# The second half of query tile 3 is projected two periods sooner

### What does this kernel compute?

```
q = (h @ Wq.T)...transpose(0, 2, 1, 3)
q = x * cos + rotate_half(x) * sin         # the same for k
logits = einsum('bhqd,bhkd->bhqk', q, repeat(k)) * scale
attn = softmax(where(causal, logits, min))
out = einsum('bhqk,bhkd->bhqd', attn, repeat(v))
```

### Which lines change?

One line. In period -1 both steps of tile 11 (22 and 23) are projected; before, they stood in periods 0 and 1. Period 0 then has no step, period 1 has step 24 alone, and from period 2 on the list is as before.

```diff
 def steps_before(n):
 
-    return max(BEFORE, min(24 + 2 * n if n < 0 else 22 + n + n // 2, 2 * len(TILES)))
+    return max(BEFORE, min(24 + 2 * n if n <= 0 else max(24, 22 + n + n // 2), 2 * len(TILES)))
```

### Where does the old version spend its time?

One profiled execution on the slowest core, in us unless ns is written; L12 is line 12 of the kernel. 1 busy time (PEld: TensorE's weight loads), 2 busy tenths in 40 slices (PEclk: granted clock), 3 DMA queues, 4 the chain that ended last, 5 costly groups with the idle time before them and its releaser, 6 DMA issues.

```text
span 442.0 us, 12341 instructions
## 1 busy us (share of the span) xinstructions
PE 424.9 (96%) x4513; PEld 308.0 (70%) x4513; DVE 356.1 (81%) x997; ACT 349.5 (79%) x643; POOL 340.1 (77%) x304
## 2 busy tenths in 40 slices
PE   8989999899999999999999999999999999999995
PEld 4556767687777787787888787887777445554554
DVE  5978798788888889889888988997976767646486
ACT  5688999889899899889989988999857476844351
POOL 5678999997699987569999986994423788485792
PEclk9999999999999999999999999999999999999998
DMA  8465435556232684524258331339110000000001
GB/s 290 157 205 196 131 75 163 146 172 183 59 120 50 192 192 126 162 50 123 67 173 191 112 108 36 111 93 207 38 25 1 1 1 3 0 1 0 25 24 50
DMA packets 57020, 44.86 MB, mean 102 GB/s; under 512 B 35768, under 2 KB 48512, under 8 KB 56960
## 3 DMA queue, kind: packets, MB, share of 16 engines
q1 hardware_dynamic: 56352, 43.41, 35.5%
q10 hardware_dynamic: 608, 0.66, 0.4%
HBM read 23.93 MB, written 11.54 MB: 80 GB/s over the span
## 4 chain that ended last, share of the span: by engine, by line
PE 70%; POOL 12%; DVE 5%; issue 4%; DMA 3%; ACT 3%; SPq 2%; DVEq 0%; ACTq 0%; POOLq 0%
PE ps L576 11%; PE ps L491 10%; PE ps L493 10%; PE ps L492 10%; PE ps L557 5%; PE ps L559 5%; PE ps L852 3%; PE ps L822 3%; PE ps L600 3%; PE ps L604 3%; PE ps L602 3%; POOL raw L1735 2%; POOL rot L1735 2%; POOL rot L1754 2%; POOL on_l L1759 2%
## 5 line engine op out<-in xcount | busy, mean ns | idle before, releaser
L1405 DVE SCALAR_TENSOR_TENSOR pl<-ps,ph 128x512 f16<-128x512 f32 (+1 forms) x128 | 105.1, 821 | 22.1 <-ACT ph L1040 18.6
L1033 ACT ACTIVATE prob<-prob,least 128x512 f32<-128x512 f32 (+3 forms) x256 | 122.5, 554 | 0.0
L1397 DVE CUSTOM_DVE_ANT_0 prob<-ps,causal 128x512 f32<-128x512 f32 (+3 forms) x256 | 117.5, 484 | 5.1 <-PE ps L559 3.9
L1040 ACT ACTIVATE ph<-ps 128x512 f16<-128x512 f32 (+1 forms) x128 | 86.8, 700 | 20.2 <-PE ps L576 17.9
L576 PE MATMUL ps<-ident,prob 128*128 128x128 f32 x640 | 81.7, 274 | 0.7 <-DVE pl L1405 0.6
L557 PE MATMUL ps<-kT_h,qT 128*128 128x512 f16 (+3 forms) x256 | 76.1, 300 | 3.7 <-DVE least L1397 2.7
L576 PEld LDWEIGHTS ps<-ident,prob 128*128 128x128 f32 x640 | 68.9, 141 | 1.9 <-DVE pl L1405 1.3
L559 PE MATMUL ps<-kT_l,qT 128*128 128x512 f16 (+3 forms) x256 | 69.7, 299 | 0.0
L600 PE MATMUL ps<-vh,ph 128*128 128x65 f16 x640 | 64.9, 194 | 0.4 <-DVE pl L1405 0.4
L602 PE MATMUL ps<-vl,ph 128*128 128x64 f16 x640 | 64.9, 193 | 0.0
L604 PE MATMUL ps<-vh,pl 128*128 128x65 f16 x640 | 64.8, 193 | 0.0
(11 more groups left out here) (239 smaller groups left out, 978.0 us busy)
## 6 DMA issues: line engine op xcount, KB each, us to landing
spill<-rot SPq DMA_DIRECT2D x20, 512.0 KB, 3.3
wst<-chunks SPq DMA_DIRECT2D x30, 256.0 KB, 4.1
qT<-spill SPq DMA_DIRECT2D x15, 512.0 KB, 3.4
kT_h<-spill SPq DMA_DIRECT2D x6, 256.0 KB, 3.7
xs<-x SPq DMA_DIRECT2D x2, 512.0 KB, 5.6
oT<-wmod SPq DMA_DIRECT2D x2, 512.0 KB, 8.7
raw<-chunks SPq DMA_DIRECT2D x4, 256.0 KB, 4.5
out<-xs SPq DMA_DIRECT2D x4, 256.0 KB, 2.1
```

The lines of the kernel that those rows point to most:

```text
L1033: act.activation(prob[:, m % 2, c], prob[:, m % 2, c], ACT.Exp, bias=least[:, m % 2, qt:qt + 1], scale=-1.0).then_inc(exp_done, 1)
L1397: ins = dve.tensor_tensor_reduce(prob[:, m % 2, at:at + w], ps[:, bank, off:off + w], causal[:, S - w:S], -1.0 / HD ** 0.5, 3.0e38, ALU.ad ...
L1405: dve.scalar_tensor_tensor(out=pl[:, m % 2, c], in0=ps[:, PT_BANK:PT_BANK + 3, :].rearrange("p a b -> p (a b)")[:, c], scalar=PROB_SCALE, ...
```

### How long did it take before?

| | |
|---|---|
| median of 3 runs | 445.84 us (444.24 to 446.95) |
| profiled execution | 443.76 us, span 442.0 us |
| TensorE busy | 424.9 us, 96% |
| VectorE, ScalarE, GpSimd busy | 81%, 79%, 77% |
| share of the chain of waits | TensorE 70%, GpSimd 12%, VectorE 5%, issue 4%, DMA 3%, ScalarE 3% |
| TensorE idle, 28 to 44 us | 2.02 us |
| TensorE idle, 44 to 60, 60 to 80, 80 to 100 us | 0.76, 1.09, 2.17 us |
| TensorE idle, 100 to 200 us | 0.01 us |

### What was expected?

GpSimd was taken as the busiest engine on the path from 44 to 82 us. A gain of 1.2 to 2.2 us and a stall of 1.4 to 2 us roughly cancel: +0.4 us, 446.2 us, range 443.3 to 448.4.

### Did it help?

Change in run time: -0.53%.

| | before | after |
|---|---|---|
| median of 20 runs each, same session | 445.78 us (443.90 to 449.79) | 443.33 us (442.82 to 446.23) |
| ratio | | 0.9947, 95% interval 0.9926 to 0.9969 |
| profiled execution, its time and span | 443.76 us, 442.0 us | 443.76 us, 442.0 us |
| TensorE idle, 28 to 44 us | 2.02 us | 2.84 us |
| TensorE idle, 44 to 60, 60 to 80, 80 to 100 us | 0.76, 1.09, 2.17 us | 1.40, 0.81, 0.84 us |

The kernel became faster by 0.5%, 2.45 us between the medians. Yet the two profiled executions took the same time.

The account below looks back on a forecast made before the run.

Parts of the forecast that it names:

- GpSimd's gap would be filled and its backlog come about 2.3 us earlier: GpSimd, idle 2.25 us before 46.32 us: query tile 3's products fill the gap, so the backlog runs about 2.3 us earlier.
- The gain on offer is 1.2 to 2.2 us: Where GpSimd's backlog ends: ScalarE's 1.2 us wait for its rotation and TensorE's 2.2 us wait for the division could go.
- The projection costs TensorE the same in either place: TensorE's projection steps, moved to period -1: the projection itself takes TensorE the same time as in the old place.
- The low half of query tile 2 would end at 53.2 us, its fetch go out at 58.1 to 58.5 us and land 3.4 us later: GpSimd and the fetch queue: low half ends at 53.2 instead of 48.45 us; fetched queries are there at 61.5 to 62 us.
- TensorE would then stall 1.4 to 2 us at the scores of head 8, and that would cancel the gain: Head 8's scores want the queries at 60.17 us; TensorE stalls 1.4 to 2 us, roughly cancelling the gain: +0.4 us.
- An idle of 2.2 us costs 2.2 us: TensorE's wait for the division of `on`, behind GpSimd's backlog: counted in the gain on offer as at most 2.2 us.
- The strongest way to a faster result: a stall under half a microsecond and the wait saved whole, about 443.5 us: Fetch for head 8 lands in time, stall under half a microsecond, 2.2 us wait saved whole: about 443.5 us.

### Why was the prediction wrong?

The main cause of the measured outcome: GpSimd multiplies query tile 3 in a gap of 2.25 us in which it waited before. By that it is 1.9 us ahead at 80 us, a wait of 1.22 us of ScalarE for it in period 9 is gone, and TensorE's longest idle in attention, in period 10, shrinks from 2.17 to 0.84 us. This gains twice. First, at full clock (executions with a mean granted clock of 0.997 or more) the changed kernel takes 443.2 us in the median and the kernel before, in another session, 444.1 us; in that other session a variant with tile 3 one period sooner, which fills the same gap, took 443.35 us. So the shorter wait is worth 0.8 to 0.9 us. Second, executions with a low clock became rare: 17 of 20 executions of the changed kernel kept 0.997 or more, of the kernel before 11 of 29. The one trace that shows TensorE's clock at half shows it just behind the idle of 2.2 us. With that idle filled by matmuls that nothing reads, in the kernel before, 11 of 12 executions kept the clock (beside them 8 of 23 unfilled); with the idle made 2.23 us long again in the changed kernel, 5 of 12 did, and it took 446.3 us. Of the 2.45 us between the medians about 1.5 us thus go with the clock. That share is found by subtraction: filling the idle moved the median of the kernel before by 1.0 us, with an interval (ratio 0.9971 to 1.0006) that touches no change.

The prediction said +0.4 us and the kernel gained 2.45 us; 443.33 us lies just above the lower end of the range, 443.3 us. Point by point:

- **GpSimd's gap would be filled and its backlog come about 2.3 us earlier.** Right: the products stand at 42.66 us, and the lead is 1.9 us at 80 us. With the steps moved alone and GpSimd's work put back there was no gain, ratio 1.0019 (0.9986 to 1.0052); with tile 3 one period sooner instead of two the ratio was 0.9954.
- **The gain on offer is 1.2 to 2.2 us.** Right in size for the wait alone: TensorE's idle of period 10 lost 1.33 us.
- **The projection costs TensorE the same in either place.** No run shows a difference; the steps moved alone, with their interval, are the test.
- **The low half of query tile 2 would end at 53.2 us, its fetch go out at 58.1 to 58.5 us and land 3.4 us later.** The order is right, and so is the first figure: 53.37 us in the trace of the changed kernel, which started late, and 53.25 us in the variant in which ScalarE repeats a rounding in period 9, whose trace started in time and which is the changed kernel up to there. The fetch went out at 58.10 and 57.35 us and took 4.0 us to land in both, so with a timely start two errors in the sum nearly cancel.
- **TensorE would then stall 1.4 to 2 us at the scores of head 8, and that would cancel the gain.** This step failed. The stall was 0.28 us with the late start and 0.2 us with the timely one. The sum set the landing against 60.17 us, where TensorE had wanted those queries before; but the change moves that point as well. ScalarE's rounding of tile 3, 1.06 us on an engine that was busy for 15.8 of the 16 us from 44 to 60 us before, comes in period 2 instead of 4, behind a wait of 0.37 us for GpSimd, and with the timely start TensorE was ready only at 61.16 us. The scores of head 8 thus came 1.2 us later than before, near the forecast, but by another path: with tile 3 one period sooner the fetch went out at 56.27 us, in good time, and the scores still began only at 61.39 us. The delay did not cancel the gain, because ScalarE is spared that rounding in period 4: by the transposes of period 10 TensorE was 0.7 us late (81.05 against 80.35 us). With 1.33 us less to wait there, it began those of period 11 0.63 us earlier than before in the variant with tile 3 one period sooner (87.12 against 87.75 us).
- **An idle of 2.2 us costs 2.2 us.** This was not said but stood in the sum, as the term for the wait of period 10, and by the subtraction above it is the larger part of the miss. In one trace of the kernel before the clock went to 0.50 behind this idle, and the transposes two periods on began 1.68 us later than in the other, 93.83 against 92.15 us, for an idle of equal length. The prediction read the wait in a trace in which the clock happened to stay up, and added its difference to a median that held the low-clock executions.
- **The strongest way to a faster result: a stall under half a microsecond and the wait saved whole, about 443.5 us.** The stall came out so, the wait did not: 0.84 us of it is left. That 443.5 us lies so near the measured 443.33 us is luck, since about 1.5 us of the gain go with the clock, which this way did not have.

The Trainium skill, "TensorE: Matmul & The Clock Gate", in the section "What's actually happening", describes a gate that lets TensorE run at 1.2 or 2.4 GHz by how busy it has lately been. The trace with the fall agrees: cut into quarters of a microsecond from 83 to 92 us, it shows 1.00 or 0.50 but for the two pieces in which the clock changes (0.98 and 0.70), and the fall came behind the idle.

What stays open: in which place the other low-clock executions lose their clock, since one trace shows a fall; among them are three of the changed kernel's 20, at 0.993 to 0.995 (445.14 to 446.23 us), and the slowest of the kernel before, mostly at 0.986 to 0.991 and 3 to 4.5 us above its full-clock median. Nor is the clock all: a few executions at full clock are slow too (445.06 us in the changed kernel, 446.60 us with the steps moved alone, 446.19 us with the idle filled). And as sums, rounding and store of tile 3 moved with its products in every run, the worth of each is not separated.

### What carries over to other kernels?

When an engine off the main path idles just before a long backlog, moving ready work into that gap shifts the whole backlog; price it at the wait where the backlog ends. When work moves, both sides of a wait move: redo the time at which the consumer asks, not only the time at which the data come. And before summing, see whether the profiled execution is a typical one: a trace 2 us below the median of its kernel can't show what the median pays, and a mean granted clock beside each time tells more than the spread alone.

### What did the runs show of the hardware?

TensorE's clock is not lost by every idle of the same length: 2.17 us left it at 1.00 in one execution, 2.19 us in the same place of the same kernel was followed by a stretch at 0.50, from about 87.2 to 90.6 us. That fall cost 1.68 us within two periods and left 1.4 us in the span (443.4 against 442.0 us). Idle in smaller pieces went with fewer low clocks: the variant with tile 3 one period sooner had 5.2 us of idle between 28 and 100 us, 0.8 us of that in period 10, and 11 of 12 executions kept 0.997 or more.
